# First feed-forward products from the un-normalised row sum, and high weight parts of four chunks made by transfers

**Profiler page.** How to read it: one execution, slowest core, us unless ns; L and a number is a source line. 1 busy time by engine, 2 the same in 40 slices (tenths; PEclk the granted TensorE clock), 3 DMA queues, 4 the chain that set the end, 5 groups by cost and what they waited for, 6 DMA issues and landing times.

```text
span 70.2 us, 1694 instructions; the slowest of 8 cores (69.5 to 70.3 us)
## 1 busy us (share of the span) xinstructions
PE 64.3 (92%) x605; PEld 53.3 (76%) x607; DVE 46.2 (66%) x90; ACT 51.5 (73%) x112; POOL 58.3 (83%) x67
## 2 busy tenths in 40 slices
PE   4999889869999999999999969999999999999930
PEld 1368458546898999999895229999899999999820
DVE  4118993897969999999996565539553538264720
ACT  3367489888999699999999987995084956574200
POOL 2039995789999999999679999999999999999200
PEclk9999999999999999999999999999999999999999
DMA  0989999999989999999820000000000000000002
GB/s 2 217 142 243 279 343 294 350 340 329 299 305 393 335 361 336 301 319 348 327 104 0 0 0 0 0 9 0 0 0 0 9 0 0 0 0 9 0 0 75
DMA packets 2584, 10.65 MB, mean 152 GB/s; under 512 B 520, under 2 KB 1032, under 8 KB 2320
## 3 DMA queue, kind: packets, MB, share of 16 engines
q1 hardware_dynamic: 2432, 10.52, 47.1%
q10 hardware_dynamic: 144, 0.02, 0.2%
HBM read 10.41 MB, written 0.13 MB: 150 GB/s over the span
## 4 chain that ended last, share of the span: by engine, by line
PE 55%; ACT 29%; DVE 8%; issue 4%; POOL 0%; ACTq 0%; DVEq 0%; POOLq 0%
PE ps L1076 15%; ACT dA L519 8%; PE ps L1110 8%; PE ps L1083 8%; PE ps L855 6%; PE ps L951 4%; PE ps L1100 4%; ACT early L536 3%; PE ps L966 3%; ACT ET L513 2%; DVE ch L664 2%; DVE ch L668 2%; ACT ET L530 2%; ACT early L530 2%; ACT L451 2%
## 5 line engine op out<-in xcount | busy, mean ns | idle before, releaser
L328 POOL TENSOR_TENSOR diagA<-ident,Aneg 128x256 f32<-128x256 f32 x14 | 8.2, 612 | 3.6 <-DVE Aneg L656 3.6
L825 DVE TENSOR_TENSOR softplus<-softplus,ps 128x384 f32<-128x384 f32 x8 | 4.4, 552 | 8.8 <-ACT softplus L619 7.1
L855 PE MATMUL ps<-zeros 128*128 128x512 bf16 x24 | 8.4, 464 | 1.1 <-POOL zeros L309 0.9
L519 ACT ACTIVATE dA<-dt,Aneg 128x127 f32<-128x127 f32 x28 | 8.9, 395 | 0.0
L744 DVE TENSOR_TENSOR_SCAN X<-dA,ps 128x512 f32<-128x512 f32 x7 | 8.5, 1216 | 0.5 <-PE ps L966 0.5
L619 ACT ACTIVATE softplus<-ps 128x384 f32<-128x384 f32 x8 | 3.8, 491 | 6.6 <-PE ps L1083 6.5
L370 POOL TENSOR_TENSOR ET<-ET,duT 128x512 f32<-128x512 f32 x6 | 7.6, 1275 | 0.1
L387 POOL TENSOR_TENSOR early<-wgu,early 128x384 f16<-128x384 f32 x8 | 7.2, 916 | 0.0
L966 PEld LDWEIGHTS ps<-Bh,ET 128*128 128x128 f32 x56 | 6.9, 192 | 0.2 <-issue 0.2
L1076 PE MATMUL ps<-xhi,early 128*128 128x128 f16 x96 | 6.7, 219 | 0.3 <-ACT xhi L609 0.3
L966 PE MATMUL ps<-Bh,ET 128*128 128x1 f32 x56 | 6.9, 244 | 0.0
(11 more groups left out here) (158 smaller groups left out, 165.0 us busy)
## 6 DMA issues: line engine op xcount, KB each, us to landing
wgu<-w_gu SPq DMA_DIRECT2D x8, 768.0 KB, 17.6
wd<-w_dn SPq DMA_DIRECT2D x2, 1536.0 KB, 19.5
pk<-first SPq DMA_DIRECT2D x1, 257.5 KB, 3.1
xzs<-xz SPq DMA_DIRECT2D x1, 256.0 KB, 4.5
pk<-later SPq DMA_DIRECT2D x1, 193.0 KB, 5.1
xrs<-xr SPq DMA_DIRECT2D x1, 128.0 KB, 15.7
out<-softplus SPq DMA_DIRECT2D x1, 128.0 KB, 1.9
ident<-eye SPq DMA_DIRECT2D x1, 64.0 KB, 3.0
```

What stands on the lines that cost most here:

```text
L328: nc.gpsimd.tensor_tensor(diagA[:, h, i:i + PAIR, :], ident[:, :].unsqueeze(1).to_broadcast([P, PAIR, P]), Aneg[:, h * NS + PAIR * s:h * N ...
L519: ins = nc.scalar.activation(dA[:, n - PAIR, h, 1:], dt[:, h, T + 1:], ACT.Exp, scale=Aneg[:, h * NS + n:h * NS + n + 1])
L855: ins = mm(ps[:, bank, :], zeros[:, :].to_broadcast([P, P]), zeros[:, :].to_broadcast([P, 512]), start=True, stop=True, skip_group_check=True)
```

**Timings so far.**

- time, median of 3 runs: 72.05 us (71.93 to 72.07)
- the profiled execution: its own time: 72.08 us
- its span, slowest core: 70.3 us
- spans of the 8 cores: 69.5 to 70.3 us
- mean granted TensorE clock: 0.997 to 1.000
- busy share of the span: TensorE matmul, VectorE, ScalarE, GpSimd: 92%, 66%, 73%, 83%
- DMA: read from HBM, end of the loads: 10.41 MB, about 36 us

**Task.**

```python
x = x + tanh(g_xattn[0]) * mamba(ctx, layernorm(x))      # scan over 256 steps, + D*u, * silu(layernorm(x))
h = layernorm(x)                                         # (h - mean) / sqrt(var + 1e-5), over 256
logits = h @ gate_w.T                                    # 32 experts
w = softmax over the 8 largest logits, 0 elsewhere
g, u = h @ w_gate_proj.T, h @ w_up_proj.T                # 32 x 96 units each
out = x + tanh(g_ffn[0]) * ((silu(g) * u * w) @ w_down_proj)
```

**Modification.** GpSimd issues two transfers that read the float32 gate and up weights of chunks 1 to 4 and write them as float16, the high parts; ScalarE's conversions of chunks 0 to 4 are gone. The float32 loads are issued in another order. The last two steps of the scan are summed transposed, with channels on the partitions (`YT`), so that `x` (now also loaded transposed) is added to give `xpT`, and gate and up of chunk 0 and gate of chunk 1 are float32 matmuls from `xpT`, with a column of ones that gives the sums of the weights. VectorE takes the mean out (`centre`) and multiplies by the reciprocal root (`scale`) in PSUM. The logits come from `xpT` and a gate matrix with its mean taken out. All eight `down` products are split float16, and lag their chunk by three. The filling matmuls after the scan and in part of its last steps are gone.

The core of the diff:

```diff
-            for c in range(CHUNKS):
+            for c in (1, 2, 3):
                 sp.dma_start(wgu[:, c, :, :, :], w_gu[c]).then_inc(gu_in[c], 16)
-                if c in (2, 5):
-                    i = c // 3
-                    sp.dma_start(wd[:, i * M // 2:(i + 1) * M // 2, :], w_dn[i]).then_inc(wd_in[i], 16)
-                if c == 2:
-                    sp.dma_start(xrs[:, :], xr).then_inc(xr_in, 16)
+            sp.dma_start(wd[:, 0:M // 2, :], w_dn[0]).then_inc(wd_in[0], 16)
+            sp.dma_start(wgu[:, 0, :, :, :], w_gu[0]).then_inc(gu_in[0], 16)
+            sp.dma_start(xrs[:, :, :], xr).then_inc(xr_in, 16)
+            for c in (4, 5):
+                sp.dma_start(wgu[:, c, :, :, :], w_gu[c]).then_inc(gu_in[c], 16)
+            sp.dma_start(wd[:, M // 2:, :], w_dn[1]).then_inc(wd_in[1], 16)
+            for c in (6, 7):
+                sp.dma_start(wgu[:, c, :, :, :], w_gu[c]).then_inc(gu_in[c], 16)
...
-            for s in range(1, 6):
+            for s in range(1, 4):
                 diagonals(s)
+
+            pool.wait_ge(later_in, 16)
+            highs = early[:, :].bitcast(F16).rearrange("p (c a x) -> p c a x", c=CAST, a=2)
+            for i in range(CAST // 2):
+                pool.dma_start(highs[:, 2 * i:2 * i + 2, 0, :],
+                               w_gu[1 + 2 * i:3 + 2 * i].rearrange("c p w k u -> p c (w k u)")).then_inc(high_in[i], 16)
+
+            diagonals(4)
+            diagonals(5)
...
-            diagonal(7, 0)
             pool.wait_ge(duT_kept, 1)
             leave_first()
-            diagonal(7, 1)
+            diagonals(7)
             leave_both(2)
-            split_low_half(0, 0, 0)
+            split_low_half(1, 1, 0)
             leave_both(3)
-            split_low_half(0, 0, 1)
+            split_low_half(1, 1, 1)
             leave_both(4)
-            split_low_half(0, 1, 0)
-            split_low_half(0, 1, 1)
+            split_low_half(2, 0, 0)
+            split_low_half(2, 0, 1)
             leave_both(5)
-            split_low_half(1, 0, 0)
+            split_low_half(2, 1, 0)
             leave_both(6)
-            split_low_half(1, 0, 1)
-            split_low_half(1, 1, 0)
+            split_low_half(2, 1, 1)
+            split_low_half(3, 0, 0)
             leave_both(7)
             pool.wait_ge(z_sigmoid, 1)
             pool.wait_ge(zn_ready, H)
             nc.gpsimd.tensor_tensor(sz[:, :, :], zn[:, :, :], ez[:, :, :], ALU.mult).then_inc(sz_ready, 1)
-            split_low_half(1, 1, 1)
-            for c in range(2, 6):
+            split_low_half(3, 0, 1)
+            split_low_down(0)
+            split_low(3, 1)
+            split_low_down(1)
+            for c in range(4, CHUNKS):
                 split_low(c, 0)
                 split_low(c, 1)
-            split_low(6, 0)
-            split_low(6, 1)
-            split_low_down(2)
-            split_low_down(3)
-            split_low_down(4)
-            split_low(7, 0)
-            split_low(7, 1)
-            for c in range(5, CHUNKS):
-                split_low_down(c)
+                split_low_down(c - 2)
+            split_low_down(CHUNKS - 2)
+            split_low_down(CHUNKS - 1)
...
-            split_high_half(0, 0)
-            hist_decay(3)
             own_decay(4)
             own_decay(5)
-            split_high_half(0, 1)
-            hist_decay(4)
+            hist_decay(3)
             own_decay(6)
...
-            split_high_half(2, 0)
-            split_high_half(2, 1)
-            act.wait_ge(tg_ready, 1)
-            act.wait_ge(szT_psum, 1)
-            nc.scalar.activation(szT[:, :], pszT, ACT.Identity, scale=tg[:, 0:1]).then_inc(szT_ready, 1)
-            split_high(3)
-            split_high(4)
+            split_high_down(0)
+            act.wait_ge(y_added, STEPS - 2)
+            nc.scalar.activation(Yt[:, :], Y, ACT.Copy).then_inc(Y_kept, 1)
+            act.wait_ge(gate_centred, 1)
+            nc.scalar.activation(gate_c[:, :], pgate_c, ACT.Copy).then_inc(gate_kept, 1)
+            split_high_down(1)
+            split_high_down(2)
...
+            act.wait_ge(row_psum, 1)
+            nc.scalar.activation(row[:, :, :].rearrange("p a t -> p (a t)"), prow, ACT.Copy).then_inc(row_kept, 1)
+            weight_sums(0, 0)
+            weight_sums(0, 1)
+            nc.scalar.preload_act_table_set("silu_and_others")
+            weight_sums(1, 0)
+            act.wait_ge(xn_ready, 1)
+            nc.scalar.activation(x2[:, :], xp, ACT.Copy).then_inc(x2_kept, 1)
+            split_high_half(5, 1)
...
+            def last_product(h):
+
+                dve.wait_ge(c_ready, GROUPS)
+                dve.wait_ge(scanned, STEPS - 1)
+                tile = X[:, LATE - PAIR:LATE, h, :]
+                nc.vector.tensor_tensor(tile, tile, crows[:, GROUP - PAIR:GROUP, :], ALU.mult).then_inc(prod_done, 1)
...
+            dve.wait_ge(tg_ready, 1)
+            dve.wait_ge(sz_ready, 1)
             dve.wait_ge(xr_in, 16)
-            nc.vector.tensor_tensor(xp, yz, xrs[:, :], ALU.add).then_inc(xp_ready, 1)
-            dve.wait_ge(xp_ready, 1)
+            for h in range(H):
+                dve.wait_ge(YT_ready, h + 1)
+                nc.vector.scalar_tensor_tensor(YT(h), YT(h), tg[:, 0:1], sz[:, h, :], ALU.mult, ALU.mult).then_inc(yz_ready, 1)
+                dve.wait_ge(yz_ready, h + 1)
+                nc.vector.tensor_tensor(xpT[:, h, 0:T], YT(h), xrs[:, h, :], ALU.add).then_inc(xp_ready, 1)
+            dve.wait_ge(xpT_psum, 1)
             nc.vector.bn_stats(st2[:, :], xp).then_inc(x_stats, 1)
...
+            def centre(c, w):
+
+                dve.wait_ge(row_kept, 1)
+                dve.wait_ge(wsum_kept, 2 * c + w + 1)
+                for i in range(CM):
+                    block = blocks(c, w)[:, i, :]
+                    ins = nc.vector.scalar_tensor_tensor(block, row[:, 0, :], wsum[:, 2 * c + w, i:i + 1], block,
+                                                         ALU.mult, ALU.add)
+                ins.then_inc(centred, 1)
+
+            def scale(c):
+
+                dve.wait_ge(centred, 2 * c + 1)
+                nc.vector.tensor_tensor(blocks(c, 0), blocks(c, 0), row[:, 1, :].unsqueeze(1).to_broadcast([P, CM, T]),
+                                        ALU.mult).then_inc(g_scaled, 1)
+
+            centre(0, 0)
+            scale(0)
+            centre(0, 1)
+            dve.wait_ge(weT_psum, 1)
+            dve.wait_ge(row_kept, 1)
+            nc.vector.tensor_tensor(weTR, weT, row[:, 1, :], ALU.mult).then_inc(weTR_ready, 1)
+
...
+            routed_gate(0)
+            hidden(0)
+            centre(1, 0)
+            hidden_low(0)
+            scale(1)
+            routed_gate(1)
+            hidden(1)
+            for c in range(2, CHUNKS):
+                routed_gate(c)
+                hidden_low(c - 1)
+                hidden(c)
+            hidden_low(CHUNKS - 1)
...
+            def turned():
+
+                s = STEPS - 2
+                pe.wait_ge(driven, STEPS - 1)
+                pe.wait_ge(prod_done, s + 1)
+                for k in range(PAIR):
+                    for h in range(H):
+                        mm(YT(h), ident[:, :], X[:, PAIR * (s - 1) + k, h, :], start=(k == 0), stop=True,
+                           skip_group_check=True)
+                pe.wait_ge(Y_kept, 1)
+                for h in range(H):
+                    mm(YT(h), Yt[:, h * P:(h + 1) * P], ident[:, :], is_transpose=True, start=False,
+                       stop=True, skip_group_check=True)
+
+            def last_added(h):
+
+                pe.wait_ge(prod_done, STEPS + h)
+                for k in range(PAIR):
+                    ins = mm(YT(h), ident[:, :], X[:, LATE - PAIR + k, h, :], start=False, stop=True,
+                             skip_group_check=True)
+                ins.then_inc(YT_ready, 1)
...
+                if s == STEPS - 1:
+                    turned()
+                    continue
...
-                if s >= STEPS - 3:
-                    keep_pace(FILL_STEP)
-            add_products(STEPS - 1)
-
-            keep_awake(4, FILL_NORM)
-            pe.wait_ge(yz_ready, 1)
-            keep_awake(4, FILL_NORM)
-            pe.wait_ge(xp_ready, 1)
-            keep_awake(4, FILL_NORM)
-            pe.wait_ge(x_stats, 1)
-            keep_awake(4, FILL_NORM)
-            pe.wait_ge(x_log, 1)
-            keep_awake(4, FILL_NORM)
-
+                if s == STEPS - 3:
+                    centred_gate()
+            for h in range(H):
+                last_added(h)
+
+
+            def whole_half(c, w, k, ready):
+
+                bank = ps[:, w * SUMS + c, :]
+                pe.wait_ge(xp_ready, k + 1)
+                for i in range(CM):
+                    ins = mm(bank[:, i * WIDE:(i + 1) * WIDE], wgu[:, c, w, k, i * P:(i + 1) * P], xpT[:, k, :],
+                             start=(k == i == 0), stop=(k == H - 1), skip_group_check=True)
+                if k == H - 1:
```

(199 more changed lines are left out.)

129 lines of the change are left out of this document (56 added, 73 removed).

**Predicted.** TensorE was taken to bound the kernel from first gate to last down product. Terms -3.4 - 0.3 + 1.0 - 0.7 + 0.6 + 1.0 = -1.8 us, with 0.3 us given back for handovers: 70.5 us, range 69.2 to 72.6 us.

**Outcome.** Run time went up by 15.3%.

The kernel became slower: 86.36 us median of 4 runs (83.14 to 89.13), against 72.06 us. A program on all eight cores has a second, slower state, and the ratio 1.1525 (95% interval 1.1488 to 1.1563) compares only the runs counted as free of it, 83.14 us and a fifth one of 82.89 us; the ratio of the medians is 1.198. The forecast was 70.5 us. The profiled execution took 83.87 us; its cores spanned 76.8 to 82.1 us, with granted clocks of 0.891 to 0.978, where before they spanned 69.5 to 70.3 us at 0.997 or more. In every run every core has stretches of low clock of its own length, so the rows are read by core: core 2, the slowest, and core 0, with a short low stretch.

The account below looks back on a forecast made before the run.

Parts of the forecast that it names:

- the strongest way to the other side: Main way to be slower: converting transfers hold GpSimd or land late, scan and weights slip 3 us, 73.5 us; slower 0.18.
- The gap between the last product of the scan and the first feed-forward matmul: Serial stretch behind the scan, 4.2 us; first float32 matmul 0.8 to 0.9 us after the last scan product, 3.4 us off.
- The scan was to end up to 0.3 us earlier: Before the first scan: earlier states could give up to 0.3 us of the 0.55 us there.
- The feed-forward part: TensorE's path behind the scan: products, transposes and centring waits together, said to grow by 1.9 us.
- three float32 products: Gate and up products on TensorE: 1.35 us each against 1.01 us for split float16, adding 1.0 us.
- cheaper down products: Two down products on TensorE fall from 1.35 to 0.98 us, 0.7 us off.
- small transposes: On TensorE's path: rows of mean and root, their transposes and the transposes of x add about 0.6 us.
- waits for the centring: First down product waits for VectorE's centring and scaling of chunk 0, estimated at 1.0 us.
- nearly a second bound: GpSimd, which ended at 65.41 us before, was to have about 2 us less work.

**Why the prediction was wrong.**

The main cause of the slowdown is that the high weight parts came by transfer, and that GpSimd needed the first of them while the DMA engines were still full of other loads. With the high parts made by ScalarE again and the rest of the change kept, the kernel took 74.3 us instead of 86.36 (fastest run 82.89); with the transfers alone put into the kernel before, it took 82.46 us (fastest run 81.03) instead of 72.01. The chain on the slowest core is: the first transfer, issued at about 9 us, landed at about 27.2 us; GpSimd, which works in order, stood before its first low split (for 2.9 to 6.1 us on the eight cores); the scaling of the scan's states stood behind that split; TensorE then had nothing to do, its granted clock fell from 1.0 (2.4 GHz) to 0.5 (1.2 GHz) for 3 us to over 13 us depending on the core, and the scan's exponents and states ran at half speed. With the later loads held until the first transfer had landed, the landing took 9.7 us instead of 18.3 and the time was 75.08 us. With filling matmuls in TensorE's waits, and the landing as late, it was 79.85 us.

By the medians the 14.3 us divide like this: 6.5 us for the low clock behind the waits (86.36 - 79.85), 5.5 us for the late landing with the issue (79.85 - 74.3), 1.6 us for filling matmuls that the change had taken out of the last steps (74.3 - 72.7), and 0.65 us for the rest of the change (72.7 - 72.05). About 1 us of the 5.5 was made by the filling matmuls of that run, and against the fastest run of the changed kernel the low clock is 3.0 us instead of 6.5. So the border between the first two parts is known only roughly.

The Trainium skill, "DMA: Bandwidth & Descriptors", section "Issuing engines are not separate DMA queues", says that transfers of all issuing engines run on the same 16 DMA engines and interleave. The trace agrees: the landing took 9.7 us instead of 18.3 when the other queue was held.

The failed step: the sum of the prediction held nothing for the landing of the transfers. It named this path only as the strongest way to the other side (late landing, waiting splits, late scaling of the states) and priced it at 3 us, 73.5 us in all. That mechanism was right as far as the scan, its price was not: on core 2 the last products of the scan started 4.7 us later with the transfers than without them (42.62 against 37.91 us, some 1 us of it by the filling matmuls that kept the clock high), and 6.9 us later again where nothing filled TensorE's waits (49.47 us). The price of the low clock that follows an idle TensorE was missing altogether. The profile of the kernel before held the warning. This is the busy share of its DMA engines in tenths, in 40 slices of 1.76 us:

```profile
DMA  0989999999899999999910000000000000000002
```

They were 80 to 100% busy from 2 us to about 35 us, and GpSimd began its first low split at 21.21 us. A transfer issued into such a stream at 9 us could not be counted on to land in 12 us; the prediction had the late landing as a risk and did not work out a time for it.

The other steps, point by point:

- The gap between the last product of the scan and the first feed-forward matmul was to shrink by 3.4 us. It shrank by 2.8: from the start of the last products to the first feed-forward matmul it is 2.16 us instead of 4.97. The prediction put 0.8 to 0.9 us between the end of the last product and the first matmul; the additions of TensorE, two VectorE operations (0.36 and 0.29 us) and the handovers took 1.4 us.
- The scan was to end up to 0.3 us earlier. With the high parts made by ScalarE again its last products started about 1.0 us later (37.91 us on core 2, against 36.94 on the slowest core before). In that trace GpSimd waits 1.16 us for the exponential of the last step, which the change had put behind two more decays of ScalarE; it scales these states at 34.05 us, before at 32.48. That this order costs the whole 1.0 us was not tried.
- The feed-forward part was to grow by 1.9 us: three float32 products 1.0, cheaper down products -0.7, small transposes 0.6, waits for the centring 1.0. It grew by 2.0 to 2.2 us, so the total held. Its terms held less well: on a core with an undisturbed clock TensorE waited there 0.25, 0.32 and 0.21 us ahead of three of the down products, less than the 1.0 us said, and worked longer.
- The filling matmuls that the change took out had no term at all. Put back in the kernel with ScalarE's high parts they gave 1.6 us, 74.3 to 72.7 us. Without them the clock fell on six cores, on the slowest although TensorE was busy 1.97 to 2.00 of each 2 us; what it did in the 2 us before the fall was matmuls of 32, 128 and 1 columns and two filling ones of 256.
- GpSimd was named as nearly a second bound, with 2 us less work. Its last split ended at 65.41 us before; on an undisturbed core of the kernel with ScalarE's high parts it ended at 66.54 us, and the last down product waited 0.21 us for it. The 2 us taken away were lost again by the last scaling of the states, 1.6 us later, and by four waits for ScalarE's high parts behind it, 2.2 us together.

The Trainium skill, "TensorE: Matmul & The Clock Gate", Part 1, says that the throttled clock is the default state and activity releases it, with two levels. The traces agree on the levels: in the stretches shown the granted clock is 0.50 or 1.00, apart from those that a change falls into. They agree on the activity where filling matmuls stood in the waits and the clock stayed at 1.00. They also show a fall while TensorE was busy 1.97 to 2.00 of each 2 us, and low stretches of over 13 us with TensorE shown as fully busy.

So the part that was forecast as the gain brings none: with neither the transfers nor the low clocks the change took 72.7 us against 72.05. Against the 2.7 us won behind the scan stood 1.1 us by which the scan ended later and 2.2 us in the feed-forward part.

**What to carry to other kernels.**

Before moving work from an engine to a transfer, work out when that transfer lands from the DMA share of the stretch in which it runs, and look at what stands behind its first user in that engine's order. When a wait opens ahead of TensorE, price the low clock behind it too; in this kernel it cost the slowest core 6.9 us on top of 4.7. Filling matmuls that looked like waste held the clock here (74.3 us without 14 of them, 72.7 with them), so take them out one place at a time, with the clock of all cores in view.

**What the runs showed of the hardware.**

- Two converting transfers (1.57 MB read and 0.79 MB written each) held GpSimd for 1.66 us to issue. The first took 18.3 us to land beside a full queue of loads and 9.7 us with that queue held.
- By an estimate from the queue shares, the two transfers held the 16 DMA engines for 10.2 us (12.4% of 82.1 us), which is 309 GB/s of the 3.15 MB read; the loads moved 10.52 MB in 33.3 us (40.6%), 316 GB/s. So they cost the engines about what their float32 bytes would cost as a plain load, and the end of the loads moved from about 35 to about 45 us.
- In the changed kernel's trace the clock fell behind TensorE's first wait, near 14 us, on cores 1, 2 and 6 (waits of 0.96, 1.51 and 1.73 us) and not on the other five (0.60 to 1.37 us). The length of the wait alone therefore does not decide it. Around the second wait, near 28 us (2.2 to 5.4 us), it fell on all eight.
- How long the clock stayed low behind the second wait differed by core in one execution, from 3 us (cores 0 and 1) to over 13 us (cores 2 and 4), while PE showed as fully busy in both. The times of the runs, 82.89 to 89.13 us, go with this spread: the slowest core had a mean clock of 0.843 and 0.844 in the two longest runs and of 0.910 and 0.911 in the two shortest. What decides it was not tried.
